# The first attention operand of an adaLN block, loaded two heads at a time and as its parts get ready

## The chip, the core and the metric

The kernel runs on one core of one Trainium2 chip. The metric is device time in microseconds, median of the runs shown. TensorE (PE) multiplies, VectorE (DVE) and ScalarE (ACT) read PSUM, GpSimd (POOL) works in SBUF, and DMAs are issued from SyncE's queue (SP) and from ScalarE's own.

## The reference

Eight batch entries of 512 tokens by 256 channels pass through an adaptive layer norm, a latent attention with 16 heads, a second layer norm and a gated feed-forward part.

```
mod = (_silu(L0_c) @ L0_wmod).reshape(L0_c.shape[0], 6, 1, -1)
h = _layernorm(x, axis=-1) * (1 + ca) + sa
kv_latent = x @ w_kv_down
k_c = (kv_latent @ w_kv_up_k)    q_c = (x @ w_q_down @ w_q_up)
k_r = apply_rope(x @ w_k_rope)   q_r = apply_rope(x @ w_q_rope)   # the same for all heads
scores = einsum('bqhd,bkhd->bhqk', [q_c, q_r], [k_c, k_r]) * scale
out = softmax(scores) @ v_c
x = x + ga * (out @ w_out)
h = _layernorm(x) * (1 + cb) + sb
x = x + gb * (fwht(silu(h @ W1.T) * (h @ W3.T)) @ W2.T)
```

## The kernel before, in words

Every product is made of float32 numbers split in a rounded "hi" and a remainder "lo", three products for one. Per batch entry, q and k (content) and the rotated part (rope) are split in hi and lo, and DMAs lay them on top of each other in the tile `stack[g]`, one for each group g of four heads: rows 0 to 47 hold three rope parts, the next 48 rows three content parts (part 0 is Q_HI with K_HI, part 1 Q_HI with K_LO, part 2 Q_LO with K_HI), and side 0 is q, side 1 is k. One matmul of 96 rows then gives a 128x512 tile of scores. Scores are computed twice: first a "max tile" (L639) that DVE reduces (L1059) to row maxima, six steps (LEAD) ahead of the second, the "score tile" (L647), which ACT turns into exponentials. A step has four of each. There are 16 steps per entry, 16 tiles per group.

The order of all work is written out by hand. `body` runs once with kinds FIRST (nothing to attend to yet: it makes q, k and v of entry 0 and the first 24 max tiles), then SECOND, then six times MIDDLE, then LAST; the feed-forward part `body2` follows. `OPENING` lists at which step of FIRST PE does which product (task "in0" and "in1" transpose the normed x, "kvrope" makes the latent and the rope inputs, "q0", "k0", "v0", "q1", "k1" and "v1" follow), and `VECTOR_AT` and `SCALAR_AT` do the same for DVE and ACT in later bodies.

In the opening, SP loads in this order: `first` (c, the identity for transposes and `wkr_raw`, the weights of kvrope), x of entry 0, `wmod_sb` columns 0 to 511 (semaphore `wmod_a`), `wq_raw`, `wb_raw`, `trig`, the rest of wmod (`wmod_b`), x of entry 1. PE warms up with three multiplies (L493) until `wmod_a`, makes the modulation (L485), and transposes xn (L534). On POOL, `weights_lo(0)` makes `wkr_lo` (L1208), which waits for ACT's `wkr_hi` (L738), and behind it `deviation(0)` makes the reciprocal deviation `rstd` (L1162, L1164), which DVE needs for xn (L942).

Of the first stack, SP moves the rope's side 0 and content parts 0 and 2, ACT's queue the rope's side 1 and content part 1, all with four heads each:

```
if k.kinds == FIRST and s == 6:
    act.wait_ge(rlo_done, 1)
    ...
    act.wait_ge(lo_done, 2)
    for side in range(2):
        to, source = content_part(0, 1, side)
```

POOL copies the staged rope rows to two heads of `stack[0]` (L1203), ACT to the other two (L776, `rope_half`). PE's first max tile waits for `stack_loaded[0]` and `rope_copied[0]`. Behind each max tile of FIRST stands one multiply whose result nobody reads (L678). `later_modulation` (L485 again, 16 rows in the trace) and `raw_gates` (L520) are PE's further products with wmod.

Of the kernel before, what the change touches and what calls it, by code (L numbers as in the profile page):

```python
# [30 lines left out]
def adaln_block(nc, x_in, first_in, wmod, wq_in, wb_in, w1t, w3t, w2t, trig_in, hada_in, out):  # L31
# [15 lines left out]
    J = 4  # L47
# [24 lines left out]
    with ctx:  # L72
# [77 lines left out]
        x_first, x_second, x_rest, hada_sb = (sem(n) for n in ("x_first", "x_second", "x_rest", "hada_sb"))  # L150
        silu_c = sem("silu_c")
# [156 lines left out]

        def terms_of(a, b):

            return ((a[0], b[0]), (a[1], b[0]), (a[0], b[1]))


        def content_part(g, part, side):

            which = ((Q_HI, K_HI), (Q_HI, K_LO), (Q_LO, K_HI))[part][side]
            return (stack[g][CONTENT_AT + part:CONTENT_AT + 3 * HD:3, side, :, :],
                    parts[J * HD * (g % 2):J * HD * (g % 2 + 1), g // 2, which, :])
# [17 lines left out]
        STATS_FIRST = {(7, 0): 0, (7, 2): 1, (8, 0): 2, (8, 2): 3}  # L336
        AGGREGATE_FIRST = (8, 3)
# [4 lines left out]
        def _(sp):  # L342
            sp.dma_start(first[:, :], first_in).then_inc(first_in_sb, 16)
            sp.dma_start(x[:, 0, :, :], x_in[0].rearrange("(t p) d -> p t d", p=P)).then_inc(x_first, 16)
            wmod_rows = wmod.rearrange("(t p) n -> p t n", p=P)
            sp.dma_start(wmod_sb[:, :, 0:2 * D], wmod_rows[:, :, 0:2 * D]).then_inc(wmod_a, 16)
            sp.dma_start(wq_raw[:, :], wq_in).then_inc(wq_in_sb, 16)
# [14 lines left out]
            def stage_rope(n, sides):  # L362

                wait(sp, rlo_done, n + 1)
                wait(sp, rope_copied[NG - 1], n)
                for part, sources in enumerate(ROPE_PARTS):
                    for a in sides:
                        move(rope_rows[HD * part:HD * (part + 1), a, :], sources[a][a * HD:(a + 1) * HD, :], rope_staged)

            def load_stack(n, g, before, which=(0, 1, 2)):  # L370
# [4 lines left out]
                for part in which:  # L375
                    for side in range(2):
                        move(*content_part(g, part, side), stack_loaded[g])
# [30 lines left out]
            def body(k):  # L408
# [25 lines left out]
                if k.nxt:  # L434
                    stage_rope(k.b + 1, (0, 1) if k.cur else (0,))
                    load_stack(k.b + 1, 0, k.cur, (0, 1, 2) if k.cur else (0, 2))
# [41 lines left out]
        def _(pe):  # L478
# [11 lines left out]
            def warm_up(times):  # L490

                for _ in range(times):
                    nc.tensor.matmul(ps[:, MAXB, 0:first.shape[1]], ident, first[:, :], start=True, stop=True)  # L493

            pe.wait_ge(first_in_sb, 16)
            warm_up(3)
# [106 lines left out]
            def body(k):  # L603
# [7 lines left out]
                for s in range(STEPS):  # L611
                    g, kt = divmod(s, TT)
                    coming = max_at(k, s)
                    if k.kinds == FIRST and s == 2:
                        query_weights()
                        warm_up(1)
# [3 lines left out]
                    if k.kinds == FIRST and s == 4:  # L620
                        pe.wait_ge(wq_lo_done, 1)
                        pe.wait_ge(wb_lo_done, 1)
                    if k.kinds == FIRST and s == 6:
                        raw_gates()
                    if k.kinds == FIRST and s == 10:
                        pe.wait_ge(gate_moved, 1)
                        later_modulation()

                    def max_tile(j):
                        n, mg, qt = coming  # L630
                        if qt == 0 and j == 0:
                            wait(pe, stack_loaded[mg], LOADED * (n + 1))
# [6 lines left out]
                        nc.tensor.matmul(ps[:, MAXB + bank_turn(n, at), :], stack[mg][0:MROW, 0, j, qt * P:(qt + 1) * P],  # L639
                                         stack[mg][0:MROW, 1, j, :], start=True, stop=True).then_inc(max_full, 1)  # L640
# [93 lines left out]
        def _(act):  # L734
            act.wait_ge(first_in_sb, 16)
            nc.scalar.activation(silu_ct[:, :, :].rearrange("p t b -> p (t b)"), ct, ACT.Silu).then_inc(silu_c, 1)

            nc.scalar.copy(flat(wkr_hi[:, :, :]), wkr_raw).then_inc(w_hi_done, 1)  # L738
# [19 lines left out]
            def body(k):  # L758
                for s in range(STEPS):
# [3 lines left out]
                    if k.kinds == FIRST and s == 6:  # L763
                        act.wait_ge(rlo_done, 1)
                        for part, sources in enumerate(ROPE_PARTS):
                            nc.scalar.dma_start(rope_rows[HD * part:HD * (part + 1), 1, :].bitcast(f32),
                                                sources[1][HD:2 * HD, :].bitcast(f32)).then_inc(rope_staged, 16)
                        act.wait_ge(lo_done, 2)
                        for side in range(2):
                            to, source = content_part(0, 1, side)  # L770
                            nc.scalar.dma_start(to.bitcast(f32), source.bitcast(f32)).then_inc(stack_loaded[0], 16)
                        act.wait_ge(gate_psum, 1)
                        nc.scalar.copy(gate_in, ps[0:B, SCB + 1, :]).then_inc(gate_moved, 1)
                    if k.kinds == FIRST and s == 10:
                        act.wait_ge(rope_staged, STAGED)
                        nc.scalar.copy(stack[0][0:3 * HD, :, J // 2:J, :],  # L776
                                       rope_rows.bitcast(f32).rearrange("p a (o s) -> p a o s", o=1)
                                       .to_broadcast([3 * HD, 2, J // 2, S])).then_inc(rope_half, 1)
# [49 lines left out]
            def read_task(k, name):  # L828
# [16 lines left out]
                elif name == "kvrope":  # L845
# [3 lines left out]
                    if k.kinds == FIRST:  # L849
                        act.wait_ge(rope_added, 1)  # L850
                        nc.scalar.copy(r_hi[:, :], rope_c[0:PART, :]).then_inc(rhi_done, 1)
                elif name[0] in "qk":
# [3 lines left out]
                    nc.scalar.copy(parts[:, n, Q_HI if name[0] == "q" else K_HI, :], ps[:, bank, :]).then_inc(hi_done, 1)  # L856
                elif name[0] == "v":
# [53 lines left out]
        def _(dve):  # L911
# [15 lines left out]
            for t in range(TT):  # L927
                statistics(0, 0, t)
# [62 lines left out]
            def body(k):  # L991
                for s in range(STEPS):
# [3 lines left out]
                    if k.kinds == FIRST and s == 10:  # L996
                        modulation(1, SCB + 1)
                    for j in range(J):
                        if k.steady:
                            for name in VECTOR_AT.get((s, j), ()):  # L1000
                                steady_part(k, name)
                        if k.ffn and (s, j) == (2, 2):
                            invert_sums(k.b - 1, 1)
                        if not k.steady and j == J - 1:
                            for name in k.at(s, ahead(5)):
                                read_task(k, name)
                        if max_at(k, s):
                            reduce_max(*max_at(k, s), j)
# [21 lines left out]
            def steady_part(k, name):  # L1030
# [16 lines left out]
                elif name == "aggregates":  # L1047
                    if k.kinds == SECOND:
                        for t in (0, 1, 2, 3):
                            normed_statistics(2, t)  # L1050
# [5 lines left out]
            def reduce_max(n, mg, qt, j):  # L1056
                at = J * (TT * mg + qt) + j
                wait(dve, max_full, TILES * n + at + 1)
                nc.vector.tensor_reduce(out=maxima[mg % 2][:, TT * j + qt:TT * j + qt + 1], in_=ps[:, MAXB + bank_turn(n, at), :],  # L1059
                                        axis=AX.X, op=ALU.max).then_inc(max_free, 1)  # L1060
# [93 lines left out]
        def _(pool):  # L1154
# [43 lines left out]
            def copy_rope(n, g, before, heads=J):  # L1198
# [4 lines left out]
                nc.gpsimd.tensor_copy(stack[g][0:3 * HD, :, 0:heads, :],  # L1203
                                      rope_rows.bitcast(f32).rearrange("p a (o s) -> p a o s", o=1).to_broadcast([3 * HD, 2, heads, S])).then_inc(rope_copied[g], 1)
# [35 lines left out]
            def body(k):  # L1240
# [22 lines left out]
                if k.kinds == FIRST:  # L1263
                    copy_rope(0, 0, False, J // 2)
                    copy_rope(0, 1, False)
# [110 lines left out]
```

## Time and profile before

| what | us |
|---|---|
| median of 3 runs (lowest, highest) | 786.22 (785.16, 786.62) |
| the profiled execution | 785.39 |
| its span in the trace | 783.5 |
| PE busy in it | 766.5 |
| DVE, ACT, POOL busy | 516.1, 446.0, 391.3 |
| first max tile on PE starts at | 27.60 |

The profiled execution is 0.83 us under the median, and 1.9 us of it lie outside the span. Times of the trace count from the start of the span. All that the change touches lies in its first 60 us.

### The profile page before, as it was taken

How to read it: one execution, taken by the hardware profiler on the slowest of the kernel's cores; microseconds unless marked ns; L12 is line 12 of the kernel's file. 1: busy time of each engine (PE TensorE's matmuls, PEld its weight loads, DVE VectorE, ACT ScalarE, POOL GpSimd, SP SyncE). 2: the span in 40 equal slices, each digit the busy share in tenths (PEclk: the TensorE clock that was granted, in tenths of full speed). 3: DMA queues.
4: the chain of work that ended last, by engine and by line, in shares of the span. 5: the costliest groups of instructions: out<-in, count | busy, mean ns of one | idle time of the engine just before them, and what ended most of it. 6: DMA issues, size and time to landing. Idle time of an engine off the chain costs nothing.

```text
span 783.5 us, 12411 instructions
## 1 busy us (share of the span) xinstructions
PE 766.5 (98%) x4260; PEld 539.2 (69%) x4260; DVE 516.1 (66%) x925; ACT 446.0 (57%) x853; POOL 391.3 (50%) x303
## 2 busy tenths in 40 slices
PE   7999999999999999999999999999999999999997
PEld 4655556656666656656656554588889898988987
DVE  5798788888887897888787774763343435334242
ACT  2277778777777877877777776741323424142330
POOL 3765686485484584675666514364142322424111
PEclk9999999999999999999999999999999999999999
DMA  6602423323324223223323260001010100101010
GB/s 192 188 16 85 112 70 100 96 69 117 80 74 129 62 83 121 69 76 95 83 66 116 56 214 25 23 21 34 2 33 0 33 31 3 33 0 33 0 33 28
DMA packets 44976, 52.99 MB, mean 68 GB/s; under 512 B 14328, under 2 KB 26424, under 8 KB 44928
## 3 DMA queue, kind: packets, MB, share of 16 engines
q1 hardware_dynamic: 43648, 51.75, 22.6%
q10 hardware_dynamic: 1280, 0.62, 0.4%
q8 instruction: 26, 0.43, 0.2%
q14 instruction: 22, 0.18, 0.1%
HBM read 16.39 MB, written 4.47 MB: 27 GB/s over the span
## 4 chain that ended last, share of the span: by engine, by line
PE 90%; DVE 3%; ACT 2%; DMA 2%; POOL 1%; issue 1%; SPq 1%; POOLq 0%; ACTq 0%; DVEq 0%
PE ps L528 29%; PE ps L639 15%; PE ps L554 15%; PE ps L647 15%; PE ps L726 12%; PE ps L534 2%; DVE maxima L1059 1%; ACT probs_ab L826 1%; DMA wmod_sb<-wmod 1%; DMA stack<-neg_max 1%; PE ps L678 1%; DMA stack<-parts 1%; PE ps L573 0%; SPq L355 0%; PE ps L592 0%
## 5 line engine op out<-in xcount | busy, mean ns | idle before, releaser
L1059 DVE TENSOR_REDUCE maxima<-ps 128x1 f32<-128x512 f32 x512 | 320.4, 682 | 73.7 <-PE ps L639 72.9
L826 ACT ACTIVATE probs_ab<-ps 128x512 f32<-128x512 f32 x344 | 187.0, 606 | 54.6 <-PE ps L647 51.4
L639 PE MATMUL ps<-stack 96*128 96x512 f32 x512 | 213.9, 418 | 2.8 <-DMA stack<-parts 1.9
L647 PE MATMUL ps<-stack 97*128 97x512 f32 x512 | 207.9, 410 | 2.1 <-ACT probs_ab L826 1.1
L639 PEld LDWEIGHTS ps<-stack 96*128 96x128 f32 x512 | 97.3, 190 | 71.0 <-DVE maxima L1059 39.0
L1203 POOL CAST stack<-rope_rows 48x4096 fp32r<-48x4096 f32 (+1 forms) x32 | 113.1, 3547 | 56.4 <-DMA rope_rows<-r_hi 32.2
L884 ACT ACTIVATE silu_sb<-ps 128x512 f32<-128x512 f32 x64 | 38.2, 597 | 162.9 <-PE ps L528 162.9
L647 PEld LDWEIGHTS ps<-stack 97*128 97x128 f32 x512 | 96.6, 190 | 47.6 <-ACT probs_ab L826 15.6
L826 ACT ACTIVATE probs_c<-ps 128x512 f32<-128x512 f32 x168 | 92.8, 605 | 25.8 <-PE ps L647 23.7
L1125 DVE TENSOR_TENSOR hid<-ps,silu_sb 128x512 f32<-128x512 f32 x64 | 44.2, 691 | 94.9 <-PE ps L528 90.1
L1180 POOL TENSOR_TENSOR h_lo<-h_raw,h_hi 128x512 fp32r<-128x512 f32 x30 | 38.3, 1288 | 120.6 <-ACT h_hi L746 120.6
L554 PE MATMUL ps<-probs_ab,v_ones 128*32 128x512 f32 x688 | 86.8, 599 | 0.0
L528 PE MATMUL ps<-h_hi,w_hi 128*128 128x512 f32 x256 | 80.9, 397 | 0.0
L528 PE MATMUL ps<-h_hi,w_lo 128*128 128x512 f32 x256 | 80.4, 395 | 0.0
L528 PE MATMUL ps<-h_lo,w_hi 128*128 128x512 f32 x256 | 80.2, 394 | 0.0
L726 PE MATMUL ps<-w_lo,hid_hi 128*128 128x256 f32 x256 | 72.4, 283 | 0.0
L726 PE MATMUL ps<-w_hi,hid_lo 128*128 128x256 f32 x256 | 72.4, 283 | 0.0
L726 PE MATMUL ps<-w_hi,hid_hi 128*128 128x256 f32 x256 | 72.4, 283 | 0.0
L1324 POOL TENSOR_TENSOR x<-x,y_gated 128x256 f32 (+1 forms) x32 | 22.6, 737 | 77.1 <-DVE y_gated L1150 77.1
L528 PEld LDWEIGHTS ps<-h_lo,w_hi 128*128 128x128 f32 x256 | 48.2, 188 | 11.3
L1150 DVE TENSOR_TENSOR y_gated<-ps,gate_now 128x256 f32<-128x256 f32 x32 | 11.5, 419 | 67.5 <-PE ps L726 67.5
L528 PEld LDWEIGHTS ps<-h_hi,w_lo 128*128 128x128 f32 x256 | 48.2, 188 | 11.2
(126 smaller groups left out, 1082.8 us busy)
## 6 DMA issues: line engine op xcount, KB each, us to landing
stack<-parts SPq DMA_DIRECT2D x190, 128.0 KB, 2.9
x<-x_in SPq DMA_DIRECT2D x8, 512.0 KB, 4.1
attn<-pv_sb SPq DMA_DIRECT2D x32, 128.0 KB
inv<-inv_dram SPq DMA_DIRECT2D x16, 256.0 KB
out<-x SPq DMA_DIRECT2D x7, 512.0 KB, 3.1
gate_now<-gates_dram SPq DMA_DIRECT2D x16, 128.0 KB, 3.7
wmod_sb<-wmod SPq DMA_DIRECT2D x1, 1024.0 KB, 10.3
w_raw<-w2t SPq DMA_DIRECT2D x1, 1024.0 KB, 5.8
```

Of the source, the lines that this page charges most:

```text
L528: last = nc.tensor.matmul(dst, a, b, start=start and i == 0, stop=i == n_terms - 1)
L554: last = nc.tensor.matmul(ps[2 * HD * j:2 * HD * (j + 1), PVB, :], v_ones[:, pt, J * pg + j, :, :].rearrange("p d o -> p (d o)"), probs_of ...
L639: nc.tensor.matmul(ps[:, MAXB + bank_turn(n, at), :], stack[mg][0:MROW, 0, j, qt * P:(qt + 1) * P], stack[mg][0:MROW, 1, j, :], start=True ...
L647: nc.tensor.matmul(ps[:, SCB + bank_turn(k.b, at), :], stack[g][0:MROW + 1, 1, j, kt * P:(kt + 1) * P], stack[g][0:MROW + 1, 0, j, :], sta ...
L726: last = nc.tensor.matmul(ps[:, OB + t, 0:D], h[:, m, rows], w[:, m, :], start=m == 0 and i == 0, stop=m == HT - 1 and i == 2)
L826: nc.scalar.activation(probs_of(k.b, s)[:, j, :], ps[:, SCB + bank_turn(k.b, J * s + j), :], ACT.Exp, scale=SCALE).then_inc(exp_done, 1)
L884: nc.scalar.activation(silu_sb[:, m % 2, :], ps[:, GB + m % 2, :], ACT.Silu).then_inc(silu_done, 1)
L1059: nc.vector.tensor_reduce(out=maxima[mg % 2][:, TT * j + qt:TT * j + qt + 1], in_=ps[:, MAXB + bank_turn(n, at), :], axis=AX.X, op=ALU.max ...
L1125: nc.vector.tensor_tensor(hid[:, m % 2, :], ps[:, UB + m % 2, :], silu_sb[:, m % 2, :], ALU.mult).then_inc(hid_done, 1)
L1180: nc.gpsimd.tensor_tensor(h_lo[:, i, :], h_raw[:, i, :], h_hi[:, i, :].bitcast(f32), ALU.subtract).then_inc(h_lo_done, 1)
L1203: nc.gpsimd.tensor_copy(stack[g][0:3 * HD, :, 0:heads, :], rope_rows.bitcast(f32).rearrange("p a (o s) -> p a o s", o=1).to_broadcast([3 * ...
L1324: nc.gpsimd.tensor_tensor(here, here, y_gated[:, t, :], ALU.add).then_inc(res_done, 1)
```

## The change

It has five parts. (1) `first` is loaded without the weights `wkr_raw`, which come as a DMA of their own behind `wmod_a`; x of entry 0 comes in two DMAs. (2) The warm-up is six multiplies of 144 columns in place of three of 400, and the one behind `query_weights` is gone. (3) The first stack is moved two heads at a time: heads 0 and 2 first (semaphore `half_loaded`, six DMAs), heads 1 and 3 behind them (`stack_loaded[0]`), each DMA as soon as its part is there, on SP's and ACT's queue; the tiles of group 0 go head by head in the order 0, 2, 1, 3. (4) `raw_gates` goes ahead of k0, the copy of the gates behind k1 on ACT, `later_modulation` behind the third max tile. On ACT q0's hi part goes ahead of r_hi. (5) In SECOND the layer norm's statistics, which stood together at step 1, go to steps 2 and 3.

```
+        def place_of(body, mg, qt, j):
+            return (FIRST_HEADS[qt], j) if body.kinds == FIRST and mg == 0 else (j, qt)
-            sp.dma_start(first[:, :], first_in).then_inc(first_in_sb, 16)
-            sp.dma_start(x[:, 0, :, :], x_in[0].rearrange("(t p) d -> p t d", p=P)).then_inc(x_first, 16)
+            head = 2 * B + P
+            sp.dma_start(first[:, 0:head], first_in[:, 0:head]).then_inc(first_in_sb, 16)
+            for i, loaded in enumerate((x_first, x_first_rest)):
+                tiles = slice(2 * i, 2 * i + 2)
+                sp.dma_start(x[:, 0, tiles, :], x_in[0].rearrange("(t p) d -> p t d", p=P)[:, tiles, :]).then_inc(loaded, 16)
             wmod_rows = wmod.rearrange("(t p) n -> p t n", p=P)
             sp.dma_start(wmod_sb[:, :, 0:2 * D], wmod_rows[:, :, 0:2 * D]).then_inc(wmod_a, 16)
+            sp.dma_start(wkr_raw, first_in[:, head:]).then_inc(wkr_in_sb, 16)
+            def open_stack():
+                sp.wait_ge(hi_done, 1)
+                move(*content_part(0, 0, 0, 0), half_loaded)
+                sp.wait_ge(rhi_done, 1)
+                for side in range(2):
+                    move(*rope_part(0, side), rope_staged)
+                sp.wait_ge(rlo_done, 1)
+                move(*rope_part(1, 1), rope_staged)
+                move(*content_part(0, 1, 0, 0), half_loaded)
+                sp.wait_ge(lo_done, 1)
+                move(*content_part(0, 2, 0, 0), half_loaded)
+                sp.wait_ge(lo_done, 2)
+                move(*content_part(0, 1, 1, 0), half_loaded)
+                for part in range(3):
+                    for side in range(2):
+                        move(*content_part(0, part, side, 1), stack_loaded[0])
-            warm_up(3)
+            warm_up(6)
...
                         query_weights()
-                        warm_up(1)
...
+                        if k.kinds == FIRST and (s, j) == (STEPS - LEAD, J - 1):
+                            pe.wait_ge(gate_moved, 1)
+                            later_modulation()
...
+                            if k.kinds == FIRST and mg == 0:
+                                pe.wait_ge(half_loaded, 16 * STACK_DMAS)
-                        if k.kinds == FIRST and (mg, qt, j) == (0, 0, J // 2):
+                        if k.kinds == FIRST and (mg, qt, j) == (0, 2, 0):
+                            pe.wait_ge(stack_loaded[0], LOADED)
                             pe.wait_ge(rope_half, 1)
...
+            act.wait_ge(wkr_in_sb, 16)
             nc.scalar.copy(flat(wkr_hi[:, :, :]), wkr_raw).then_inc(w_hi_done, 1)
...
+                                (hi_done, 2, content_part(0, 0, 1, 0), half_loaded), (hi_done, 2, content_part(0, 2, 1, 0), half_loaded)):
...
+                    if k.kinds == FIRST and name == "q0":
+                        act.wait_ge(rope_added, 1)
+                        nc.scalar.copy(r_hi[:, :], rope_c[0:PART, :]).then_inc(rhi_done, 1)
+                        act.wait_ge(rhi_done, 1)
+                        for part, side in ((1, 0), (2, 1)):
+                            to, source = rope_part(part, side)
+                            nc.scalar.dma_start(to.bitcast(f32), source.bitcast(f32)).then_inc(rope_staged, 16)
+                        act.wait_ge(rlo_done, 1)
+                        to, source = rope_part(2, 0)
+                        nc.scalar.dma_start(to.bitcast(f32), source.bitcast(f32)).then_inc(rope_staged, 16)
...
+                        if k.kinds == SECOND and (s, j) in ((2, 1), (2, 3)):
+                            for t in (j - 1, j):
+                                normed_statistics(2, t)
+                        if k.kinds == SECOND and (s, j) == (3, 0):
+                            steady_part(k, "aggregates")
```

What the opening has on POOL, in the changed kernel (lines of its own file; `w_hi_done` counts ACT's `wkr_hi`, which now waits for `wkr_in_sb`):

```order
L1254 TENSOR_TENSOR wkr_lo<-first,wkr_hi 128x256 [waits w_hi_done,consts]
L1208 TENSOR_TENSOR var_eps<-mean_var,eps_c 128x4 [waits aggr_done]
L1210 TENSOR_TENSOR rstd<-var_eps,half_c 128x4 [waits eps_added]
L1259 CAST wb_hi<-wb_raw 128x1024 [waits wb_in_sb]
L1262 TENSOR_TENSOR wb_lo<-wb_raw,wb_hi 128x1024 [waits h_lo_done,wb_hi_done]
```

The order of these rows is that of before: `rstd` still stands behind `wkr_lo`, whose input now comes by the later DMA.

PE at its first max tiles, before (L485 is the modulation, L639 a max tile, L678 the multiply that nobody reads):

```order
L485 MATMUL ps<-silu_ct,wmod_sb 128x8 [waits wmod_b,gate_moved]
L485 MATMUL ps<-silu_ct,wmod_sb 128x8 x7
L639 MATMUL ps<-stack 128x512 [waits rope_copied0,stack_loaded0]
L678 MATMUL ps<-wq_hi,wkr_hi 128x512 [waits lo_done]
```

and in the changed kernel (L676 is the max tile, L715 the multiply, L518 the modulation):

```order
L676 MATMUL ps<-stack 128x512 [waits rope_copied0,half_loaded]
L715 MATMUL ps<-wq_hi,wkr_hi 128x512 [waits lo_done]
L676 MATMUL ps<-stack 128x512
L715 MATMUL ps<-wq_hi,wkr_hi 128x512 [waits lo_done]
L676 MATMUL ps<-stack 128x512
L715 MATMUL ps<-wq_hi,wkr_hi 128x512 [waits lo_done]
L518 MATMUL ps<-silu_ct,wmod_sb 128x8 [waits wmod_b,gate_moved]
L518 MATMUL ps<-silu_ct,wmod_sb 128x8 x7
L676 MATMUL ps<-stack 128x512 [waits max_free]
```

The modulation moved from ahead of the first max tile to between the third and the fourth.

DVE in SECOND, before (L1059 reduces a max tile, L913 and L922 are the statistics, L1109 is q0's lo part):

```order
L1059 TENSOR_REDUCE maxima<-ps 128x1 [waits max_full] x29
L913 BN_STATS stats<-x 128x6 [waits x_rest]
L913 BN_STATS stats<-x 128x6
L913 BN_STATS stats<-x 128x6 [waits x_rest]
L913 BN_STATS stats<-x 128x6
L922 BN_AGGR mean_var<-stats 128x2 [waits stats_done,h_ready]
L922 BN_AGGR mean_var<-stats 128x2 x3
L1059 TENSOR_REDUCE maxima<-ps 128x1 [waits max_full] x5
L1109 TENSOR_TENSOR parts<-ps,parts 128x512 [waits hi_done,stack_loaded1]
```

and in the changed kernel, where the statistics are spread over the reductions of steps 2 and 3:

```order
L1105 TENSOR_REDUCE maxima<-ps 128x1 [waits max_full] x30
L954 BN_STATS stats<-x 128x6 [waits x_rest]
L954 BN_STATS stats<-x 128x6
L1105 TENSOR_REDUCE maxima<-ps 128x1 [waits max_full]
L1155 TENSOR_TENSOR parts<-ps,parts 128x512 [waits hi_done,stack_loaded1]
L1105 TENSOR_REDUCE maxima<-ps 128x1 [waits max_full]
L954 BN_STATS stats<-x 128x6 [waits x_rest]
L954 BN_STATS stats<-x 128x6
L1105 TENSOR_REDUCE maxima<-ps 128x1 [waits max_full]
L963 BN_AGGR mean_var<-stats 128x2 [waits stats_done,h_ready]
```

The four statistics left the place behind the 29th reduction; they now stand behind the 33rd and the 35th.

## Rows read from the trace of the kernel before

**Rows 1.** The page: span, and the chain that ended last by engine.

```profile
span 783.5 us, 12411 instructions
...
PE 90%; DVE 3%; ACT 2%; DMA 2%; POOL 1%; issue 1%; SPq 1%; POOLq 0%; ACTq 0%; DVEq 0%
```

**Rows 2.** The chain in order of time: start us, us, what.

```profile
1.66 6.67 DMA wmod_sb<-wmod
8.46 1.92 PE ps L485 x16
...
23.34 4.22 DMA stack<-parts
27.60 0.72 PE ps L639
...
47.17 1.32 DVE stats L913 x4
```

**Rows 3.** Timeline of all engines: start us, us, engine, line, out<-in, [idle before].

```profile
3.44 0.39 ACT L738 CAST wkr_hi<-first 128x256 fp32r<-128x256 f32 x1
3.97 0.72 POOL L1208 TENSOR_TENSOR wkr_lo<-first,wkr_hi 128x256 fp32r<-128x256 f32 x1 [1.43 <-ACT wkr_hi L738]
...
6.82 0.20 POOL L1162 TENSOR_TENSOR var_eps<-mean_var,eps_c 128x4 f32<-128x4 f32 x1 [2.13 <-DVE mean_var L922]
7.10 1.02 POOL L1164 TENSOR_TENSOR rstd<-var_eps,half_c 128x4 f32<-128x4 f32 x1
8.16 1.38 DVE L942 TENSOR_SCALAR xn<-x,mean_var,rstd 128x256 f32<-128x256 f32 x4 [1.42 <-POOL rstd L1164]
...
10.24 1.59 PE L534 MATMUL ps<-first,xn 128*128 128x128 f32 x8
...
13.33 1.20 PE L493 MATMUL ps<-first 128*128 128x400 f32 x2
13.51 1.29 DVE L1096 TENSOR_TENSOR h_lo<-h_raw,h_hi 128x512 fp32r<-128x512 f32 x2
...
15.96 0.68 DVE L1070 TENSOR_TENSOR trig<-ps,trig 32x512 f32<-32x512 f32 x1 [0.56 <-PE ps L573]
...
18.12 0.62 ACT L851 CAST r_hi<-trig 32x512 fp32r<-32x512 f32 x1 [1.58 <-DVE trig L1075]
...
18.83 0.68 DVE L1081 TENSOR_TENSOR r_lo<-trig,r_hi 32x512 fp32r<-32x512 f32 x1
...
23.11 5.43 POOL L1203 CAST stack<-rope_rows 48x2048 fp32r<-48x2048 f32 x2 [5.80 <-DMA rope_rows<-r_hi]
```

**Rows 4.** DMA issues from 0 to 30 us: count, KB each, median us to landing.

```profile
wmod_sb<-wmod SPq DMA_DIRECT2D x1, 512.0 KB, 6.7
...
wq_raw<-wq_in SPq DMA_DIRECT2D x1, 256.0 KB, 7.2
...
first<-first_in SPq DMA_DIRECT2D x1, 200.0 KB, 2.5
```

**Rows 5.** DMAs that read `parts`, 0 to 45 us (128 KB each).

```profile
DMA to landing us min/median/max: 2.5/3.1/4.2
```

**Rows 6.** DMAs of `rope_rows`, 0 to 45 us (32 KB each).

```profile
DMA to landing us min/median/max: 2.0/2.0/2.1
```

**Rows 7.** Stretches: PE, PEld, DVE, ACT, POOL busy, granted PE clock, DMA.

```profile
10.70:14.00 3.30, 3.30 (x12) 2.59 (x10) 2.02 (x3) 1.90 (x3) 1.04 (x1) 0.50 0.91 315
...
24.00:27.70 3.70, 1.78 (x17) 1.69 (x16) 1.72 (x8) 2.80 (x4) 3.70 (x2) 1.00 0.92 228
27.80:31.10 3.30, 3.30 (x9) 2.54 (x9) 2.26 (x4) 0.00 (x0) 3.07 (x5) 0.50 0.58 180
```

**Rows 8.** DVE's timeline, 26 to 75 us.

```profile
30.91 7.90 DVE L1059 TENSOR_REDUCE maxima<-ps 128x1 f32<-128x512 f32 x13 [0.16 <-PE ps L639]
...
54.55 2.48 DVE L1059 TENSOR_REDUCE maxima<-ps 128x1 f32<-128x512 f32 x4 [0.82 <-PE ps L639]
```

**Rows 9.** PE's timeline, 44 to 62 us.

```profile
55.52 0.40 PE L639 MATMUL ps<-stack 96*128 96x512 f32 x1
```

More of the change, by code:

```diff
@@ L307, in max_at, with content_part, rope_part @@
             return (body.b + 1, (u - STEPS) // TT, u % TT) if body.nxt else None
+        def place_of(body, mg, qt, j):
+            return (FIRST_HEADS[qt], j) if body.kinds == FIRST and mg == 0 else (j, qt)
         def terms_of(a, b):
             return ((a[0], b[0]), (a[1], b[0]), (a[0], b[1]))
-        def content_part(g, part, side):
+        def content_part(g, part, side, half=None):
             which = ((Q_HI, K_HI), (Q_HI, K_LO), (Q_LO, K_HI))[part][side]
-            return (stack[g][CONTENT_AT + part:CONTENT_AT + 3 * HD:3, side, :, :],
-                    parts[J * HD * (g % 2):J * HD * (g % 2 + 1), g // 2, which, :])
+            first_head, step = (0, 1) if half is None else (half, 2)
+            return (stack[g][CONTENT_AT + part:CONTENT_AT + 3 * HD:3, side, first_head:J:step, :],
+                    parts[J * HD * (g % 2) + first_head:J * HD * (g % 2 + 1):step, g // 2, which, :])
+        def rope_part(part, side):
+            return rope_rows[HD * part:HD * (part + 1), side, :], ROPE_PARTS[part][side][side * HD:(side + 1) * HD, :]
         max_row = lambda g: stack[g][MROW:MROW + 1, 0, :, :].rearrange("o j (t q) -> o (j t) q", q=P)
@@ L360, in load_x, with stage_rope, load_stack @@
                 sp.dma_start(x[:, b, :, :], x_in[b].rearrange("(t p) d -> p t d", p=P)).then_inc(x_rest, 16)
-            def stage_rope(n, sides):
+            def stage_rope(n):
                 wait(sp, rlo_done, n + 1)
                 wait(sp, rope_copied[NG - 1], n)
[L366 to L370, printed above, removed]
+                for part in range(3):
+                    for side in range(2):
+                        move(*rope_part(part, side), rope_staged)
+            def open_stack():
[11 more added lines that the diff above has]
+                move(*content_part(0, 1, 1, 0), half_loaded)
+                for part in range(3):
+                    for side in range(2):
+                        move(*content_part(0, part, side, 1), stack_loaded[0])
+            def load_stack(n, g, before):
                 if before:
@@ L374, in load_stack @@
                 wait(sp, lo_done, 2 * (2 * n + (g // 2 + 1)))
-                for part in which:
+                for part in range(3):
                     for side in range(2):
@@ L763, in body @@
                     if k.kinds == FIRST and s == 6:
[L764 to L771, printed above, removed]
+                        for semaphore, count, moved, signals in (
+                                (hi_done, 2, content_part(0, 0, 1, 0), half_loaded), (hi_done, 2, content_part(0, 2, 1, 0), half_loaded)):
+                            act.wait_ge(semaphore, count)
+                            nc.scalar.dma_start(moved[0].bitcast(f32), moved[1].bitcast(f32)).then_inc(signals, 16)
+                    if k.kinds == FIRST and s == 10:
                         act.wait_ge(gate_psum, 1)
                         nc.scalar.copy(gate_in, ps[0:B, SCB + 1, :]).then_inc(gate_moved, 1)
-                    if k.kinds == FIRST and s == 10:
                         act.wait_ge(rope_staged, STAGED)
-                        nc.scalar.copy(stack[0][0:3 * HD, :, J // 2:J, :],
+                        nc.scalar.copy(stack[0][0:3 * HD, :, 1:J:2, :],
                                        rope_rows.bitcast(f32).rearrange("p a (o s) -> p a o s", o=1)
@@ L927, in _ @@
             for t in range(TT):
+                if t == 2:
+                    dve.wait_ge(x_first_rest, 16)
                 statistics(0, 0, t)
@@ L1196, in add_attention, with copy_rope @@
                 nc.gpsimd.tensor_tensor(here, here, (y_last if n == B - 1 else y_gated)[:, 2 * i:2 * i + 2, :], ALU.add).then_inc(x1_done, 1)
-            def copy_rope(n, g, before, heads=J):
+            def copy_rope(n, g, before, step=1):
                 wait(pool, rope_staged, STAGED * (n + 1))
```

54 lines of the change are left out of this document (25 added, 29 removed).

## The prediction

> **What bounds the kernel now.** Read first the page's chain by engine: 90% of the 783.5 us is PE [rows 1]. What delays or frees PE in the opening shifts all behind it one for one, since no work starts at a fixed time. The change touches the first 60 us, so next comes the chain in order of time [rows 2]. It begins with the DMA of wmod (to 8.33), then the modulation; it then waits for a DMA of the stack, issued at 23.34 and 4.22 us long, which lets the first max tile start at 27.60. The timeline [rows 3] gives the steps between. From 30.91 on DVE is the limit: 13 reductions in 7.90 us, 0.60 each [rows 8], and the statistics at 47.17 stand in the chain [rows 2]. I follow three points: T, where PE has finished kvrope and DVE starts on it (15.96, [rows 3]); the first max tile (27.60, T + 11.64); and the start of the fourth reduction (30.91).
>
> **The opening DMAs and T.** Ahead of wmod_a stood 200 KB of `first` and 512 KB of x; now 72 and 512, so it lands some 0.5 us earlier, by its own rate (512 KB in the 3.4 us behind x, worked out from the 6.67 of [rows 2] and x's end at 4.9, where the statistics begin). That is worth nothing if something else ends later, and it does. POOL's order is kept: `wkr_lo`, then `var_eps` and `rstd`. Before, the weights were there at 3.3 and `wkr_lo` was done at 4.69, 2.1 us before `var_eps` had its input [rows 3]: free. Now `wkr_raw` (128 KB) comes behind wmod_a. The same 1,224 KB that landed by 8.33 before (200, 512, 512) stand up to its end now (72, 512, 512, 128), which gives 8.4. Below, it could land with wmod_a at 7.9; above, wq_raw, 256 KB behind wmod_a, landed at 2.21 + 7.2 = 9.4 [rows 4]. From 8.4: the cast 0.39 and its hand-over 0.14 (3.83 to 3.97), `wkr_lo` 0.72, `var_eps` 0.20, a gap of 0.08, `rstd` 1.02, xn 1.38 [rows 3], and three hand-overs of 0.05: 12.5. Transposes started at 10.24 [rows 3], so they come 2.2 us later (1.7 to 3.2). The modulation, done by about 10, hides behind it.
>
> The warm-up behind `query_weights` (13.33, 1.20 us [rows 3]) goes. kvrope's first four products then start with h_hi, but the last two wait for h_lo, done at 14.80 [rows 3]: they would end at 15.5 in place of 15.96 at full clock; at half clock six products of 0.43 end at 16.3. So -0.45 to +0.35; I take -0.1. T moves by +2.1, to about 18.0. The shorter warm-up itself (six times 144 columns) ends before wmod_a either way: nothing, apart from the clock.
>
> **From T to the first max tile.** q0 no longer waits for `wb_lo`; its six products of 0.23 follow kvrope's at once and end at T + 1.2. ACT casts it by T + 1.9; r_hi waits for the rope sum and ends at T + 2.78, as before (18.12 + 0.62) [rows 3]. ACT then issues two rope DMAs of 0.6 and, with r_lo done at T + 3.55 [rows 3], a third from T + 4.1. Rope DMAs land in 2.0 to 2.1 [rows 6], so all are there at T + 6.2 (before, POOL's copy began at 23.11, T + 7.15 [rows 3]), and POOL's half copy, a third of the 5.43 [rows 3], ends at T + 8.0. ACT's k0 cast stands behind those three issues: T + 4.75 to 5.35, later than it would without them. k0's lo part follows at T + 6.05, and with it the last DMA on SP; ACT's last issue starts there too. The 64 KB DMA isn't in the trace. Below, 2.0, as 32 KB [rows 6]; above, 4.2, as the slowest of 128 KB [rows 5]. Nothing is queued ahead of these but small moves, so I take 2.4, nearest the rope: the first max tile at T + 8.5, which is 3.1 us less than 11.64 (2.7 to 3.5; 1.3 with 4.2).
>
> The Trainium skill ("DMA: Bandwidth & Descriptors", Rules for kernel authors) speaks against this: transfers under 64 KB are mostly overhead and should be joined. By its fit (Bandwidth and the anatomy of one DMA: 2.0 us plus bytes over 436 GB/s) 64 KB take 2.15 us as an estimate, against 2.3 for 128 KB. The trace agrees on 2.0 for the smallest, but has 2.5 to 4.2 for 128 KB [rows 5], where they queue. By the page the halves win only 0.15 us each, and the gain would have to come from starting earlier; its section on issuing engines says that a second issuing engine saves issue time only. By it the sum would be 0.25 us better than mine.
>
> **The first tiles.** Before, the modulation stood in the wait for the DMA; the tile started at 27.60, the fourth reduction at 30.91: 3.31 us, at half clock [rows 7], 0.86 a tile. Now three tiles with their multiplies at 0.47 are 1.4 us, the modulation 1.92 (its 16 rows in [rows 2]), and tile to reduction 0.45: 3.75, thus +0.45 at full clock. Its wait for the gates' copy is met: ACT does that at about T + 8.5, the two v/q1/k1 casts being shifted by little. Behind it the reductions run at 0.60, as before. Heads 1 and 3 need their six DMAs by the ninth tile, some 5.5 us behind the first, T + 14; SP issues them from T + 6.7 to 10.3, and with 3 to 4.2 us [rows 5] they land at T + 14 at most. I take 0 (0 to 0.5). The 0.25 us of mod_t on DVE falls in that gap of PE.
>
> **The statistics.** They cost the chain 1.32 + 0.38 us at 47.17 [rows 2]. Moved to steps 2 and 3, DVE has the same work before kvrope's readers; its only slack on the way is 0.82 [rows 8] plus some 0.4 in front of them, and the wait moved there is taken back: PE's last max tile of step 3 then waits for a later reduction. I follow the reductions at 0.60 from 49.0, where the statistics end now, with 0.7 for two statistics twice, 0.68 for q0's lo part and 0.38 for the aggregates: the tile starts at 55.1 in place of 55.52 [rows 9]. So -0.4 (-1.0 to 0). POOL needs the aggregates by then for work that it finishes 5 us before its next.
>
> **Sum.** +2.1 -3.1 +0.45 +0 -0.4 = -0.95. The profiled execution took 785.39, so it would take 784.4; the median of the runs is 0.83 above it, 786.22 - 0.95 = 785.3.
>
> **Rivals.** (a) *wkr_raw is no hindrance*: it lands in 2.5 us, as the first DMA did [rows 4], at 5.1, and T moves by -0.4: total -3.4, 782.8. Against it speak the 6.7 and 7.2 of the DMAs around it [rows 4]. 0.05. (b) *Small savings add up*: wkr_raw at 7.9, halves in 2.0, statistics worth 1.0: -0.95 -0.5 -0.4 -0.6 = -2.4, 783.8. 0.22. (c) *TensorE drops to 1.2 GHz at the first tiles for one stretch*. In the two half-rate stretches [rows 7] it had gone idle, or run only the modulation's 8-column products, just before (24.0 to 27.7: busy 1.78 of 3.7, much of it these). The change shortens that idle time to 1.6 us but puts 1.9 us of modulation behind it. A stretch of 3.3 us at half rate loses 1.65: -0.95 + 1.65 = +0.7, 786.9. 0.25, within the 0.2%. (d) *It stays there for two stretches*, because the modulation itself, at half rate 3.8 us of 8-column work, fills the first: +3.3 for -0.95, total +2.35, 788.6. This decides for slower from the point where the clock is half both before and behind the modulation. For it: both falls stand behind such work; against it: each stretch in the trace was 3.3 us long and ended under work. 0.13. (e) The forecast, full clock: 0.35.
>
> **The numbers.** 0.2%, 1.57 us, is about what a measurement of this kernel can tell from no change; (e) and (c) lie within it, a, b below and d above. Within each case the landing of wkr_raw moves the time by -0.5 to +1.0. Faster by over 0.2% 0.29, within 0.56, slower 0.15. Likeliest: 785.3. The range that leaves out (a) and most of (d) is 783.5 to 788.0.
>
> **What would show it.** `wkr_lo` on POOL at about 9 us instead of 3.97, with `rstd` at its heels and transposes at 12.5: if `wkr_lo` is done before 6.8, step one is wrong. T near 18.0, the first max tile near 26.5 (26 to 28), the fourth reduction near 30.3, with the granted clock 1.00 from the first tile on; if it is 0.50 there, (c) or (d). DMAs of the halves in 2.0 to 2.8 us. No wait for `stack_loaded[0]` at the ninth tile. The last max tile of step 3 in SECOND (55.52 before [rows 9]) should come at about 54.6. If PE behind 60 us isn't the same work shifted, my assumption of one for one fails.

## The result and the profile after

The changed kernel takes 788.62 us (median of 11 runs, 786.82 to 790.97) against 786.60 for the kernel before (11 runs, 784.78 to 787.15): the ratio is 1.0031, 95% interval 1.0017 to 1.0045. It is 2.0 us slower, where 785.3 and a range to 788.0 were forecast. The ratios here and below are not quotients of the medians, so the two can differ by up to 0.2%. The profiled execution is a long one, 789.55 us with a span of 788.0, and that of the kernel before a short one (785.39), so the two traces differ by 4.2 us and show about twice the loss of the medians.

The chain of the changed kernel's opening, in order of time:

```profile
2.68 5.39 DMA first<-first_in
8.09 0.41 ACT wkr_hi L776
8.64 0.72 POOL wkr_lo L1254
9.61 1.03 POOL rstd L1210
10.66 2.12 DVE xn L985 x4
...
25.72 2.31 DMA stack<-parts
```

It no longer begins with wmod, as it did in [rows 2], but with the weights `wkr_raw`, and goes through POOL's `wkr_lo`. The timeline of all engines shows the steps:

```profile
7.85 3.55 PE L518 MATMUL ps<-silu_ct,wmod_sb 128*128 128x8 f32 x16 [1.93 <-DMA wmod_sb<-wmod]
...
8.64 0.72 POOL L1254 TENSOR_TENSOR wkr_lo<-first,wkr_hi 128x256 fp32r<-128x256 f32 x1 [6.10 <-ACT wkr_hi L776]
...
10.66 2.10 DVE L985 TENSOR_SCALAR xn<-x,mean_var,rstd 128x256 f32<-128x256 f32 x4 [4.34 <-POOL rstd L1210]
10.94 1.04 POOL L1259 CAST wb_hi<-wb_raw 128x1024 fp32r<-128x1024 f32 x1 [0.31 <-DMA wb_raw<-wb_in]
...
12.82 1.97 PE L567 MATMUL ps<-first,xn 128*128 128x128 f32 x8 [1.42 <-DVE xn L985]
...
19.42 0.69 DVE L1116 TENSOR_TENSOR trig<-ps,trig 32x512 f32<-32x512 f32 x1 [1.05 <-PE ps L606]
...
28.07 0.50 PE L676 MATMUL ps<-stack 96*128 96x512 f32 x1 [1.85 <-DMA stack<-parts]
...
29.94 3.42 PE L518 MATMUL ps<-silu_ct,wmod_sb 128*128 128x8 f32 x16
...
34.02 0.69 DVE L1105 TENSOR_REDUCE maxima<-ps 128x1 f32<-128x512 f32 x1 [0.37 <-PE ps L676]
```

The reader is to see three times. T is 19.42, 3.46 us later than in [rows 3]. The first max tile is at 28.07, T + 8.65 in place of T + 11.64, so the stack gives 2.99 back. The fourth reduction is at 34.02, 5.95 us behind the first tile in place of 3.31. Stretches of the same trace show the clock (columns as in [rows 7]: PE, PEld, DVE, ACT and POOL busy, granted PE clock, DMA):

```profile
28.10:29.50 1.40, 1.40 (x5) 1.13 (x6) 1.40 (x7) 1.40 (x2) 1.40 (x1) 0.87 0.25 94
29.60:39.70 10.10, 10.10 (x34) 8.61 (x33) 6.12 (x11) 0.51 (x1) 9.79 (x8) 0.52 0.51 169
```

Half rate, 3.3 us long at the tiles in [rows 7], lasts 10 us here, from 29.1 to 39.4. It begins at the third max tile, ahead of the modulation at 29.94. PE's timeline has the step from 0.40 to 0.6 us a product (L676 is the max tile, L715 the multiply that nobody reads):

```profile
28.89 0.40 PE L715 MATMUL ps<-wq_hi,wkr_hi 128*128 128x512 f32 x1
29.12 0.59 PE L676 MATMUL ps<-stack 96*128 96x512 f32 x1
29.52 0.63 PE L715 MATMUL ps<-wq_hi,wkr_hi 128*128 128x512 f32 x1
```

PE had been idle for 1.85 us ahead of the first tile. So the modulation among the tiles did not start this fall; it ran inside it, and took 3.42 us.

DVE's first read of the second body's kvrope, T's counterpart one entry later, is at 61.60; before it was at 57.42. The first row is of the changed kernel:

```profile
61.60 0.69 DVE L1116 TENSOR_TENSOR trig<-ps,trig 32x512 f32<-32x512 f32 x1 [0.26 <-PE ps L606]
```

The second is from the timeline of the kernel before:

```profile
57.42 0.69 DVE L1070 TENSOR_TENSOR trig<-ps,trig 32x512 f32<-32x512 f32 x1 [0.39 <-PE ps L573]
```

The 4.18 us between them are +3.46 (T) -2.99 (T to first tile) +2.64 (to the fourth reduction) +1.07 (from there on: 26.51 to 27.58). The last is the half rate again: the six reductions from 34.02 on come 0.85 us apart, as PE's tiles do, where they came every 0.60 us before. The rest of the program is shifted: 726.1 us remained before, 726.4 after.

### The profile page after: what moved, and what is told of

The parts are those of the page before. It is cut to its first block, busy times and chain, and to the rows that moved or that the text cites. A ratio compares the mean times of both kernels' runs of the same rounds, so it can differ in the third digit from the quotient of the medians.

```text
span 788.0 us, 12428 instructions
## 1 busy us (share of the span) xinstructions
PE 770.3 (98%) x4264; PEld 545.4 (69%) x4264; DVE 514.6 (65%) x925; ACT 445.7 (57%) x853; POOL 392.2 (50%) x303
## 4 chain that ended last, share of the span: by engine, by line
PE 90%; DVE 3%; ACT 2%; DMA 2%; POOL 1%; issue 1%; SPq 0%; POOLq 0%; ACTq 0%; DVEq 0%
PE ps L561 29%; PE ps L676 16%; PE ps L684 15%; PE ps L587 15%; PE ps L763 12%; PE ps L567 2%; ACT probs_ab L860 1%; PE ps L715 1%; DVE maxima L1105 1%; DMA stack<-neg_max 1%; DMA first<-first_in 1%; PE ps L606 0%; PE ps L625 0%; DVE stats L954 0%; PE ps L518 0%
## 5 line engine op out<-in xcount | busy, mean ns | idle before, releaser
L676 PE MATMUL ps<-stack 96*128 96x512 f32 x512 | 214.1, 418 | 2.4 <-DMA stack<-parts 1.8
L676 PEld LDWEIGHTS ps<-stack 96*128 96x128 f32 x512 | 97.9, 191 | 69.1 <-DVE maxima L1105 36.4
```

## The experiments

**POOL's order.** The changed kernel with two lines exchanged.

```
-            weights_lo(0, wkr_lo, wkr_raw, wkr_hi)
             deviation(0)
+            weights_lo(0, wkr_lo, wkr_raw, wkr_hi)
```

> The changed kernel with one edit: on POOL the reciprocal deviation is made ahead of wkr_lo instead of behind it. Theory 1 (the late weights hold up xn through POOL's order): rstd is done near 7.7 us instead of 10.63, DVE's xn near 9.1 instead of 12.76, and xn takes 1.4 us instead of 2.10, since POOL's wb_hi cast no longer runs beside it. The transposes then wait for the modulation (11.4 at the pace of the profiled run), so they start 1.4 us earlier (12.82 to 11.4), T (start of DVE's first read of kvrope, 19.42) comes 1.4 to 2.4 us earlier and so does the end: 786.2 to 787.2 against 788.62. Rival (only TensorE's clock at the first tiles costs the time): the median does not move by more than 0.5 us.

Measured: 786.23 (12 runs), ratio to before 1.0006 (0.9991 to 1.0021), 2.4 us under the changed kernel. Its timeline:

```profile
7.33 1.38 DVE L985 TENSOR_SCALAR xn<-x,mean_var,rstd 128x256 f32<-128x256 f32 x4 [1.49 <-POOL rstd L1210]
...
8.48 3.55 PE L518 MATMUL ps<-silu_ct,wmod_sb 128*128 128x8 f32 x16 [2.54 <-DMA wmod_sb<-wmod]
...
11.89 1.95 PE L567 MATMUL ps<-first,xn 128*128 128x128 f32 x8
...
17.64 0.69 DVE L1116 TENSOR_TENSOR trig<-ps,trig 32x512 f32<-32x512 f32 x1 [0.23 <-PE ps L606]
...
26.40 0.50 PE L676 MATMUL ps<-stack 96*128 96x512 f32 x1 [1.82 <-DMA stack<-parts]
```

xn ends at 8.7 and takes 1.38 us again; the transposes now wait for the modulation (8.48 + 3.55), which runs at half pace. T comes 1.8 us earlier. Theory 1 holds, the clock alone doesn't explain the loss. Not all of the 2.4 us need be POOL's: in this trace the way from the first tile to the fourth reduction is 1.2 us shorter too (4.76 in place of 5.95), because half rate lasts 6.8 us and not 10.3.

**The modulation ahead of the first max tile.**

```
+                    if k.kinds == FIRST and s == STEPS - LEAD:
+                        pe.wait_ge(gate_moved, 1)
+                        later_modulation()
...
-                        if k.kinds == FIRST and (s, j) == (STEPS - LEAD, J - 1):
-                            pe.wait_ge(gate_moved, 1)
-                            later_modulation()
```

DVE's `modulation(1, ...)` and ACT's copy of the gates move with it.

> The changed kernel with the later modulation ahead of the first max tile again, and ACT's copy of the gates behind its two stack DMAs, as it was before. Theory 2 (the 8-column modulation between the third and fourth tile costs its own length and keeps TensorE at 1.2 GHz): first tile to fourth reduction takes 2.3 us at full clock or 3.3 at half, in place of 5.95, and half rate lasts for one stretch at most; the first tile itself comes up to 0.6 us later, if the gates' copy is late. Total 1 to 3 us less than the changed kernel, 785.6 to 787.6. Rival (the clock falls through the idle time in front of the first tile whatever stands behind it, and the place of the modulation is worth only the 1.4 us of work that it puts between the tiles): -1.0 to -1.4 with the granted clock still 0.50 at the tiles.

Measured: 786.29 (12 runs), ratio 0.9998 (0.9986 to 1.0009), 2.3 us under the changed kernel. Of its stretches:

```profile
28.70:31.20 2.50, 2.50 (x11) 1.81 (x12) 2.50 (x9) 1.45 (x1) 2.50 (x1) 0.85 0.25 86
31.30:33.40 2.10, 2.10 (x7) 1.64 (x6) 2.00 (x4) 0.00 (x0) 1.94 (x3) 0.50 0.39 130
33.50:45.00 11.50, 11.00 (x50) 7.40 (x48) 10.95 (x19) 4.72 (x7) 10.79 (x10) 0.99 0.71 213
```

Half rate lasts from 30.4 to 33.8. The first six reductions stand side by side (x6 from 29.53, 3.85 us), though PE's first tile is later, T + 9.46, since the gates' copy holds the modulation up by 0.70. So by the medians what stood between the tiles cost about 3.1 us, 2.3 net.

**The statistics, undone and alone.** First the changed kernel with the four statistics together at step 1 again; then the kernel before with them spread, as its only edit.

```
-                        if k.kinds == SECOND and (s, j) in ((2, 1), (2, 3)):
-                            for t in (j - 1, j):
-                                normed_statistics(2, t)
```

> The changed kernel with the statistics of the second body together at step 1 again. By the prediction they gave 0.4 us (0 to 1.0) in steps 2 and 3, so this is 0 to 1.0 us slower than the changed kernel, 788.6 to 789.6. Rival (the spread statistics are themselves in the way, since the chain of the changed kernel runs through all of them from 53.70 to 59.56): 0 to 1 us faster than the changed kernel.

> The kernel before with the spread statistics of the second body as its only edit. Undoing the edit in the changed kernel cost 1.4 us against 0.4 in the prediction. If the edit is worth that by itself, this is 1.4 us faster than before, 785.0, and the last max tile of step 3 starts at 54.1 in place of 55.5. Rival (the prediction's 0.4; the rest was scatter between the runs): 786.0.

Measured: undone 790.05 (6 runs), ratio 1.0052 (1.0033 to 1.0072), 1.4 us above the changed kernel, more than the 0 to 1.0 that was expected, from six runs that scatter by 3.5; alone 785.01 (12 runs), ratio 0.9991 (0.9975 to 1.0006), 1.2 us by the medians and not clear of nothing. The traces are narrower. From the fourth reduction to the read of the second kvrope the kernel before took 26.51 us, with the edit alone 26.04:

```profile
31.52 7.91 DVE L1061 TENSOR_REDUCE maxima<-ps 128x1 f32<-128x512 f32 x13 [0.16 <-PE ps L639]
...
57.56 0.69 DVE L1072 TENSOR_TENSOR trig<-ps,trig 32x512 f32<-32x512 f32 x1 [0.28 <-PE ps L573]
```

Both have the same 13 reductions in 7.9 us at the start. With the statistics undone the stretch took 28.39 (32.09 to 60.48) against 27.88 in the kernel of the first experiment (31.16 to 59.04), both with about 7 us of half rate. So the edit is worth 0.5 us in this stretch, twice. The last max tile of step 3 (55.54) comes 0.6 us sooner after the fourth reduction than before, which fits the 0.4 of the prediction and not the 1.4 of the theory. Whether there is more elsewhere the medians leave open.

**The weights early again.** `first` in one DMA, the short warm-up kept.

```
-            sp.dma_start(first[:, 0:head], first_in[:, 0:head]).then_inc(first_in_sb, 16)
+            sp.dma_start(first[:, :], first_in).then_inc(first_in_sb, 16)
...
-            sp.dma_start(wkr_raw, first_in[:, head:]).then_inc(wkr_in_sb, 16)
```

> The changed kernel with first loaded in one DMA again, wkr_raw in it, and the warm-up of six times 144 columns and x in two DMAs kept. Theory 1: wkr_lo is done near 4.7 us, rstd does not wait for it, xn ends near 9.2, wmod_a lands near 8.3, T comes 1 to 2.4 us earlier than 19.42, and the total is 786.2 to 787.6. Rival (the clock alone): within 0.5 us of 788.62. Between this one and the one with POOL's order changed, the difference is what the later place of the weights itself is worth, -0.5 to 0.3 us.

Measured: 785.89 (12 runs), ratio 1.0010 (0.9993 to 1.0027). T is 15.77, that of before, and the first tile at 24.72, T + 8.95. It is the other way to remove the same wait, and worth the same as POOL's order as far as 12 runs each can tell: 0.3 us between the two medians, with a scatter of 4.5 and 5.0 us.

**Both edits together.**

> The changed kernel with both edits of the runs before: on POOL the deviation ahead of wkr_lo, and the later modulation ahead of the first max tile. If the two costs are separate, the savings add: 2.4 and 2.3 us under the changed kernel's 788.62 give 783.9, 2.4 under the kernel before. Rival (both edits remove the same loss, a clock that is low because PE stood idle for long): no better than either alone, 786.2.

Measured: 784.04 (12 runs), ratio 0.9970 (0.9955 to 0.9985). The savings add, to 0.1 us. T 18.21, first tile 27.52, fourth reduction 30.56 (3.04 behind it). The losses are separate, and together they are 4.6 us of the change (each of these differences of medians is good to some 1.5 us).

**More multiplies ahead of the first tile, with weights late and early.** Both kernels have both edits.

```
                         later_modulation()
+                        pe.wait_ge(lo_done, 2)
+                        for _ in range(6):
+                            nc.tensor.matmul(ps[:, SCB, :], wkr_hi[:, 0, :], flat(wq_hi[:, :, :]), start=True, stop=True)
```

> The kernel with both edits, and six more multiplies of 512 columns whose result nobody reads, behind the modulation and ahead of the first max tile, 1.3 us at full clock in the time in which PE waits for the stack. Theory 2 (the clock falls at the tiles because PE stood idle or ran 8-column products before them): the granted clock stays 1.00 at the tiles in the profiled run, first tile to fourth reduction takes 2.3 us, and the median is 0.5 to 1.7 us under the same kernel without them. Rival (the fall does not hang on this gap): a stretch at 0.50 in the first tiles as before, no gain, or up to 0.5 us lost where the multiplies end after the DMA.

> The same as the kernel with six more multiplies, but with first loaded in one DMA again (its weights with it). T was 15.77 with the weights early and 17.64 with POOL's order changed and the weights late, where the modulation ran at half pace. If that comes from the place of the weights, this is up to 1.8 us faster than the kernel with late weights; if it comes from the clock's chance at the first modulation, the medians agree within 0.5 us. The best estimate is 783.0, 3.4 under the kernel before.

Measured: 785.89 (12 runs), ratio 0.9997 (0.9981 to 1.0013), and 785.44 (12 runs), 0.9987 (0.9973 to 1.0002): 1.4 to 1.9 us slower than without the multiplies. The first tile came at 26.83, T + 11.19, where it had come at T + 9.3 without them. Two stretches around the multiplies (late weights), columns as above:

```profile
25.10:26.20 1.10, 1.10 (x7) 0.93 (x7) 0.84 (x5) 1.10 (x1) 1.10 (x1) 1.00 0.32 112
26.30:26.80 0.50, 0.50 (x2) 0.34 (x2) 0.00 (x0) 0.17 (x1) 0.50 (x1) 0.50 0.08 12
```

The first tile in the same trace:

```profile
26.83 0.63 PE L680 MATMUL ps<-stack 96*128 96x512 f32 x1
```

My expectation fell twice. There was no wait to fill: with both edits the modulation ends when the first tile can start, and PE is not idle between them, so the multiplies stand in its way with their whole length (1.8 us). And they did not hold the clock: they began at full rate, and it fell 1.2 us later, 1.1 us in the other trace, as it falls without them. Half rate lasted 3.4 us as before. That the place of the weights by itself is worth nothing clear (0.45 us between the two) agrees with the pair above.

**A longer warm-up**, `warm_up(10)` for `warm_up(6)`, on top of both edits.

> The kernel with both edits (deviation ahead of wkr_lo, modulation ahead of the first max tile; 784.04), with ten warm-up multiplies of 144 columns in place of six, 20 PE rows that end near 8 us. In the traces so far the first modulation took 3.55 us in the kernels with the short warm-up in four of seven, and 1.92 with the old warm-up in two of two. Theory (PE stood idle for 2 us behind the short warm-up and starts the modulation at half rate): it takes 1.92 to 2.3 us, T is 1 to 1.7 us earlier where that happens, median 783.0 to 783.8. Rival (that pace is the clock's chance at the start of the kernel): no change, or up to 0.3 us slower, since the last warm-up rows can end after wmod_a.

Measured: 782.38 (8 runs), ratio 0.9949 (0.9932 to 0.9966), 1.7 us under the kernel with both edits and the best of the study: 4.2 under the kernel before, 6.2 under the changed one. The step of 1.7 rests on 8 runs, and the two intervals overlap. Its timeline:

```profile
2.70 4.78 PE L526 MATMUL ps<-first 128*128 128x144 f32 x20 [2.70 <-DMA first<-first_in]
...
8.04 1.92 PE L518 MATMUL ps<-silu_ct,wmod_sb 128*128 128x8 f32 x16 [0.56 <-DMA wmod_sb<-wmod]
```

The modulation takes 1.92 us and not 3.55, PE is idle for 0.56 us ahead of it and not for two, and T is 15.15, earlier than before. Over all 13 traces that modulation ran slow from its start (3.55 us) in five of the eight with 1.7 to 2.7 us of idle PE ahead of it (when the expectation was written, four of eight traces with six multiplies, and not of seven), and in none of the five with 0.6 to 1.4. Its profiled execution was a long one (785.42). It had 6.8 us of half rate from 24.0 on, although the modulation stood ahead of the tiles, but that is not what made it long: its second kvrope is read at 55.52, the earliest of all traces, and the 2 us are lost behind it, where 728.3 us remained against 726.1 before (two later bodies took 58.1 and 58.0 us, where the others take 57.1). No edit touches that part.

**The stack part alone**, on the kernel before (its loads, warm-up, POOL order and statistics), with the modulation ahead of the first tile.

> The kernel before with the two-heads-at-a-time stack alone (its DMAs on both queues, head order, gates ahead of k0), with the later modulation ahead of the first max tile, the loads and warm-up of before and the statistics of before. By the sum the first max tile then comes at T + 8.7 to 9.4 (the gates' copy may hold it up) in place of T + 11.64, and the total is 2.0 to 2.9 us under the kernel before. Rival (the earlier tile is given back at the 9th tile, at heads 1 and 3, or in the wait for the second group): less than 1 us under it.

Measured: 784.38 (12 runs), ratio 0.9975 (0.9959 to 0.9992), 2.2 us under the kernel before. T 16.11, first tile 25.74, T + 9.63: 2.0 us less than 11.64, and about what the median gained. PE doesn't wait at the ninth tile. The trace gives most of it back all the same: the fourth reduction is 1.8 us earlier than before, the read of the second kvrope (56.81) only 0.6, since half rate lasted 6.8 us at the tiles and not 3.3. The median's gain can't be followed to the end in this one execution.

**The modulation behind the eighth max tile**, otherwise as in the first experiment.

```
-                        if k.kinds == FIRST and (s, j) == (STEPS - LEAD, J - 1):
+                        if k.kinds == FIRST and (s, j) == (12, 0):
```

> The kernel with POOL's order changed and the later modulation ahead of step 12 (behind the 8th max tile), where DVE's reductions are the limit. If only the length of the modulation between tiles costs time, DVE has up to three tiles to work on meanwhile, and this costs no more than in front of the first tile, while the first tile comes at T + 8.7 instead of 9.3: 783.5 to 784.5. If the 8-column products among the tiles are what keeps the clock down, half rate lasts 6.8 us or more from about the first tile or returns behind the modulation, and this is as slow as with the modulation behind the third tile, 786.0.

Measured: 784.81 (12 runs), ratio 0.9978 (0.9964 to 0.9992): 1.4 us under the same kernel with the modulation behind the third tile, 0.8 above the one with it ahead of all, which the scatter of the runs doesn't tell from nothing. The eight tiles ahead of it ran at full clock; DVE worked through its backlog and was idle for 0.81 us, and half rate came behind the modulation:

```profile
26.30:31.90 5.60, 5.60 (x27) 3.80 (x28) 5.60 (x13) 2.01 (x2) 5.37 (x5) 1.00 0.40 138
32.00:36.00 4.00, 4.00 (x15) 3.28 (x15) 2.39 (x6) 0.00 (x0) 3.92 (x4) 0.57 0.46 151
36.00:45.00 9.00, 8.34 (x41) 5.97 (x40) 8.37 (x14) 4.73 (x7) 7.22 (x7) 1.00 0.73 210
```

That is both theories in part: a backlog hides some of the length, and here the clock falls at the end of the 8-column work (32.4) with no idle time of PE for 6 us before it. So idle time just before is not needed for a fall, and, by the changed kernel's fall at 29.1, ahead of its modulation, neither is 8-column work among the tiles. Nor does it set the length: half rate lasted 3.4 us here.

## Why the prediction was wrong

The mechanisms were named, the sum was 3.0 us too low (-0.95 forecast, +2.0 measured). The term that failed is "+0.45 at full clock" for the modulation between the third and the fourth tile: by the traces it was +2.64. Two more were short for the same reason, a clock that the sum left out: T (+2.1 forecast, +3.46 in the trace) and what follows the fourth reduction (-0.4 forecast, +1.07). Rival (d), half rate both before and behind the modulation, is what the trace shows, and the measured 788.62 is its 788.6. To the tenth that is luck, since half rate lasted three times its old length, where (d) had two, and T was late as well.

- **wkr_raw behind POOL's order**: right in mechanism, 1.4 us short at T. It was to land at 8.4 and landed at 8.07; `wkr_lo` was to run at about 9 and ran at 8.64. Put at +2.2 for the transposes, it measured 2.58 (12.82 against 10.24): xn took 2.10 us in place of the 1.38 of [rows 3]. Exchanging the two lines gave 2.4 us. T was put at 18.0 and was 19.42: besides xn, PE worked at half pace from the modulation until kvrope (its transposes took 1.97 us in place of 1.59, and the stretch from the first product of kvrope to T 2.67 against 1.84 in the first experiment). I had taken the shorter warm-up for free "apart from the clock" and left the clock out of the sum. A slip in the same part changed nothing: by the rate that it names, 128 KB less ahead of wmod_a are 0.85 us and not 0.5. With the old warm-up or a longer one the modulation took 1.92 us in all four traces; with six multiplies it took 3.55 in five of the nine and 1.92 to 2.33 in the others. In the changed kernel the wait for POOL covers that first modulation, but not the transposes and products behind it. How much of the 2.0 us comes from the warm-up is not shown: the old one was never put back by itself, and ten multiplies for six gave 1.7 on the kernel with both edits.
- **T to the first max tile, -3.1**: right, -2.99. A 64 KB half was put at 2.4 us and lands in 2.1 (median; 2.9 at most). The Trainium skill ("DMA: Bandwidth & Descriptors", Anatomy of one DMA, a fit of 2.0 us plus bytes over 436 GB/s for DMAs that GpSimd issues) gives 2.15 as its estimate, which the trace bears out better than my value did. Its rule to join small transfers (Rules for kernel authors) is said of those under 64 KB. Per byte these of 64 KB are dearer as well, 2.1 us against 3.1 for 128 KB [rows 5], but they were issued as parts got ready and the last was there sooner.
- **The first tiles, +0.45**: wrong. First tile to fourth reduction took 4.4 to 5.95 us in the four traces with the modulation behind the third tile, against 3.75 forecast and 2.7 to 3.4 with it ahead of the tiles (eight traces). All four had 6.8 us or more of half rate, where I had given this 0.13 and one stretch 0.25. Moving it back gave 2.3 us by the medians, with a first tile 0.8 later: +3.1 for +0.45. What I had got wrong is the likelihood: full clock was the case that the sum was built on, though both falls of the kernel before stood behind just such work [rows 7]. How long half rate lasts is not settled by the place alone: two traces with the modulation ahead of the tiles had 6.8 us as well, and the one with it behind the eighth tile had 3.4. What starts and ends it stays open.
- **The ninth tile, 0, and the statistics, -0.4**: right by the traces (no wait for `stack_loaded[0]`; -0.5 in the stretch). What the part had wrong is "behind it the reductions run at 0.60, as before": six of them came 0.85 apart, 1.5 us in all, which is how -0.5 became +1.07.

The terms make +2.4 (POOL's order) -3.0 (stack) +3.1 (modulation among the tiles) -0.5 (statistics) = +2.0, which is the measured difference. The first and third were measured by undoing them, the second and fourth are read from traces, so the agreement to a tenth is luck; scatter between runs of one kernel is up to 5 us. The sum also has no term of its own for the slow opening, though T was still 1.7 us later than before in the trace of the first experiment.

## What to carry to other kernels

When a load is moved back, look at every engine's program order for what stands behind its first reader: here two independent lines on POOL in the wrong order cost 2.4 us, and no wait in the diff shows it. Small-column products are cheap in the time in which PE waits anyway, and expensive between tiles, where they took their own length and, in the four traces with them behind the third tile, came with 6.8 us or more of half rate. Before filling a wait with multiplies to hold the clock, make sure that the wait is still there. Where both falls of a clock in the old trace stand behind the kind of work that a change moves, the case with the fall is the forecast and full clock the rival.

## What the runs showed of the hardware

- The granted clock reads 1.00 in the changed kernel's trace until 29.1 us, while its 16 modulation rows at 7.85 took 3.55 us, against 1.92 in other traces, also at 1.00. In all five traces with 3.55 us the column's first change is at 27.9 us or later. The column is no evidence ahead of its first change in these traces; the pace of known rows is.
- DVE's four xn instructions took 1.38 us together in the traces where POOL's work overlapped them by less than 0.2 us or not at all, and 1.78 to 2.23 where POOL's cast of `wb_hi` or its subtraction for `wkr_lo` did (2.10 with the cast from 10.94 to 11.98, above). It is one of the four that was held up: 0.40 us each for the others, 1.13 us for this one in the changed kernel, 0.81 to 1.26 over the five traces. The coincidence holds in all 13 traces, but was not isolated by an experiment.
- Six multiplies nobody reads, behind the 8-column work and ahead of the first tile, did not keep the clock up: it fell 1.1 and 1.2 us after they had begun at full rate, and they cost 1.4 to 1.9 us, about their length. Four more in the warm-up, where PE was idle, brought 1.7 (intervals overlap).
